# An attention and gated feed-forward layer on 8 cores: LayerNorm of the attention output placed one step later in the order of all engines

**Profiler page.** The page is one execution under the profiler, slowest core; times in us unless marked ns, Lnnn a source line. Parts: engine busy times, 40 slices in busy tenths (PEclk is TensorE's granted clock), DMA queues, the critical chain, the costliest instruction groups (busy, mean ns, idle before and its releaser), DMA issues.

```text
span 1576.4 us, 24998 instructions; the slowest of 8 cores (1568.7 to 1576.4 us)
## 1 busy us (share of the span) xinstructions
PE 1257.8 (80%) x5952; PEld 418.4 (27%) x5952; DVE 1388.1 (88%) x2338; ACT 1329.1 (84%) x1515; POOL 752.5 (48%) x840
## 2 busy tenths in 40 slices
PE   3676679869896998669898799759885899789848
PEld 2221223223231332213232233213221232223214
DVE  5699999899899899899999799889988899889974
ACT  5689989889789899889889799879988899889842
POOL 3211102695038652495135942396137851397472
PEclk9877989979898999869999999859996899989969
DMA  8999377687854344513752237412643144233632
GB/s 241 188 177 163 75 137 175 121 140 131 247 109 133 107 155 147 121 34 108 225 123 81 77 128 189 110 33 96 226 108 80 54 160 152 70 102 107 207 115 79
DMA packets 156112, 206.17 MB, mean 131 GB/s; under 512 B 123139, under 2 KB 123139, under 8 KB 143110
## 3 DMA queue, kind: packets, MB, share of 16 engines
q1 hardware_dynamic: 154438, 185.71, 41.0%
q0 software_dynamic: 1536, 18.88, 10.1%
HBM read 170.99 MB, written 37.76 MB: 132 GB/s over the span
## 4 chain that ended last, share of the span: by engine, by line
issue 31%; PE 29%; DVE 20%; POOL 11%; ACT 5%; DMA 3%; DVEq 1%; SPq 0%; POOLq 0%; ACTq 0%
PE pacc L652 21%; DVE srow L676 7%; PE sg L584 7%; DVE srow L672 6%; POOL x_r L1028 3%; ACT srow L795 2%; DVE st L694 2%; DMA wbuf<-wscr 2%; DVE st L695 2%; PE pacc L643 1%; POOL xrT L971 1%; POOL optT L1035 1%; POOL xkT L983 1%; POOL rs_t L936 1%; ACT tmp L859 1%
## 5 line engine op out<-in xcount | busy, mean ns | idle before, releaser
L795 ACT ACTIVATE srow<-srow,nm 128x2048 f32<-128x2048 f32 x404 | 808.5, 2004 | 79.4 <-DVE srow L676 78.9
L676 DVE TENSOR_SCALAR_CACHE_REDUCE srow<-sg,nm 128x1024 f32<-128x1024 f32 x404 | 506.9, 1281 | 40.7 <-PE sg L584 37.7
L584 PE MATMUL sg<-kb,qb 64*128 64x512 bf16 x2048 | 345.0, 417 | 228.6 <-DVE srow L676 97.1
L672 DVE TENSOR_SCALAR_CACHE_REDUCE srow<-sg 128x1024 f32<-128x1024 f32 x404 | 483.8, 1221 | 29.2 <-PE sg L584 22.5
L795 ACT ACTIVATE x_ln<-x_ln,nm 128x2048 f32<-128x2048 f32 x108 | 216.9, 2008 | 53.6 <-DVE x_ln L676 53.6
L652 PE MATMUL pacc<-wbuf,optT 128*128 128x512 bf16 x928 | 229.3, 392 | 1.7
L652 PE MATMUL pacc<-hT,wbuf 128*128 128x512 bf16 x768 | 199.3, 406 | 8.4 <-DMA wbuf<-wscr 3.3
L1021 POOL TENSOR_TENSOR opb<-tmp,alpha 128x512 bf16<-128x512 f32 x56 | 58.1, 1042 | 285.7 <-DVE alpha L760 219.0
L584 PEld LDWEIGHTS sg<-kb,qb 64*128 64x128 bf16 x2048 | 64.5, 96 | 480.1 <-issue 480.1
L676 DVE TENSOR_SCALAR_CACHE_REDUCE x_ln<-sg,nm 128x1024 f32<-128x1024 f32 x108 | 138.6, 1283 | 29.2 <-PE sg L584 26.6
L652 PE MATMUL pacc<-xkT,wbuf 128*128 128x512 bf16 x544 | 140.7, 405 | 22.2 <-ACT tmp L868 16.0
(11 more groups left out here) (92 smaller groups left out, 1373.5 us busy)
## 6 DMA issues: line engine op xcount, KB each, us to landing
wbuf<-wscr SPq DMA_DIRECT2D x91, 1024.0 KB, 6.2
x_r<-x_in SPq DMA_DIRECT2D x50, 512.0 KB, 8.6
out_tm<-x_r SPq DMA_DIRECT2D x64, 256.0 KB, 2.7
wscr<-wpk POOLq DMA_DIRECT2D x14, 1024.0 KB, 12.7
hscr<-kb SPq DMA_DIRECT2D x24, 256.0 KB, 8.7
x_ln<-x_in SPq DMA_DIRECT2D x8, 512.0 KB, 11.9
srow<-x_in SPq DMA_DIRECT2D x6, 512.0 KB, 17.5
srow<-wscr SPq DMA_DIRECT2D x3, 1024.0 KB, 6.0
```

Source lines behind the costliest of these rows:

```text
L584: mm = e.matmul(sg[(2 * n + ab) % 3][:, h * 512:(h + 1) * 512], qb[r0:r0 + 64, qo:qo + 128], kb[r0:r0 + 64, ko + h * 512:ko + (h + 1) * 51 ...
L672: e.tensor_scalar(s_rows(r, 0), src, 1.0, BIG, op0=OP.mult, op1=OP.min, accum_out=col).then_inc(s_row, 1)
L676: e.tensor_scalar(s_rows(r, 1), src, 1.0, nm[:, (r % 4) * 2:(r % 4) * 2 + 1], op0=OP.mult, op1=OP.min, accum_out=col).then_inc(s_row, 1)
L795: e.activation(s_full(r), s_full(r), AF.Exp, bias=nm[:, (r % 4) * 2 + 1:(r % 4) * 2 + 2], scale=-1.0, accum_out=zb[:, zc:zc + 1]).then_inc ...
```

**Timings so far.**

| what | value |
|---|---|
| median of 3 runs | 1582.63 us (1581.68 to 1582.98) |
| the profiled execution | 1577.97 us, its span 1576.4 us |
| busy: VectorE / ScalarE / TensorE / GpSimd | 88% / 84% / 80% / 48% |
| span of the 8 cores | 1568.7 to 1576.4 us |
| mean granted TensorE clock of the cores | 0.899 to 0.906 |
| VectorE score row, first half (L672) / second half (L676) | 1221 / 1281 ns each |
| ScalarE exponential of a row (L795) | 2004 ns each |
| ScalarE, normalization (L817) | 1229 ns each (median) |

**Task.**

```python
def attn(x, w_in, b_in, w_out, b_out):             # x: 16 x 2048 x 1024, 16 heads of 64
    x_proj = (x @ w_in.T + b_in).reshape(b, l, h, -1)
    q, k, v = jnp.split(x_proj, 3, axis=-1)
    att = softmax(jnp.einsum('blhd,bmhd->blmh', q, k) * scale, axis=2)
    opt = jnp.einsum('blmh,blhd->blhd', att, v).reshape(b, l, d)   # v is taken at the query's own place
    return opt @ w_out.T + b_out
def ffn(x, W_r, W_k, W_v, mu_r, mu_k):
    x_prev = jnp.concatenate([jnp.zeros((B, 1, C), x.dtype), x[:, :-1, :]], axis=1)
    xr = mu_r * x + (1.0 - mu_r) * x_prev
    xk = mu_k * x + (1.0 - mu_k) * x_prev
    r = sigmoid(xr @ W_r.T)
    return r * (square(relu(xk @ W_k.T)) @ W_v.T)
x = x + attn(layernorm(x), ...)
x = x + ffn(layernorm(x), ...)
```

**Change tried.** In `post_groups`, which places the second half of the layer for residual blocks 0 to 6, the statistics of tile `lt` go from step 12 + 2 lt to step 13 + 2 lt, and the scaling with its transpose from 14 + 2 lt to 15 + 2 lt. Nothing else in the list is moved; the mixing stays at the larger of `turn` and 15 + 2 lt. Residual block 7, placed by `last_block` and `last_stages`, stays as it is. The operations themselves are the same.

```diff
     for lt in range(4):
         for half in range(2):
             put(10 + 2 * lt + half, "grp", "O", w, half, lt)
-        put(12 + 2 * lt, "ln2", w, lt)
-        put(14 + 2 * lt, "norm", "ln2", w, lt)
+        put(13 + 2 * lt, "ln2", w, lt)
+        put(15 + 2 * lt, "norm", "ln2", w, lt)
     turn = {0: 20, 1: 20, 3: 24}.get(w, 18)
     for lt in range(4):
         put(max(turn, 15 + 2 * lt), "mixk", w, lt)
```

**Forecast.** VectorE was taken to set the pace in the output projection of windows 1 to 7. Idle time won less stall losses, 15.5 - 14, was stated as 1 to 4 us gained, giving 1580 us, range 1573 to 1591 us.

**After the run.** Faster: a run takes 0.72% less time than it did.

The changed kernel took 1568.28 us (median of 14 runs) beside 1580.62 us for the kernel before (14 runs, with later ones than those shown ahead). Ratio 0.9928, 95% interval 0.9909 to 0.9946, or 11 us faster. Of the profiled execution: 1568.36 us, its span 1566.8 us; spans of the 8 cores 1561.4 to 1566.8 us, mean granted TensorE clock 0.896 to 0.900 (before 0.899 to 0.906), so the clock is not what gained.

A forecast was written before the change was run, and what follows sets the result against it.

The forecast's parts named there:

- VectorE's idle time before the statistics: Output projection, windows 1 to 7: VectorE waits 18.4 us for GpSimd's add; some 85%, 15 to 16 us, counted as gained.
- the last tile's scale would come behind the mixing of two tiles: Residual blocks 2, 4, 5, 6: GpSimd's small scaling operations, moved to step 19, stand behind 12.5 us of mixing.
- ScalarE would stall for it: Same four blocks: ScalarE's normalization, reached near 669.5, waits for the scale ending near 675, over 5 us.
- VectorE loses about 3 us by it: VectorE runs on for about 6.5 us of rows, then loses about 3 us of ScalarE's stall, in each of three windows.
- 5 were forecast: Window 7: a loss of 5 us, as value projections also wait for ScalarE there.
- VectorE sets the pace: Output projection, windows 1 to 7: score rows plus two statistics passes per two steps bound the time; VectorE's idling is lost time.
- 15.5 - 14: Whole kernel: 15.5 us of VectorE's idle time won, less 14 us lost by the stalls, stated as 1 to 4 us gained.
- a cost of 14 us: Stall losses in four windows: 3 x 3 us, and 5 us in window 7.

**Why the prediction was wrong.**

The main cause of the 11 us gained: GpSimd starts its mixing with the token before 3.6 to 6.9 us earlier in five of the seven windows that the change touches, and in four of these 2.6 to 3.9 us of it are left when GpSimd ends its last square (of the greatest of either, window 5, 1.1 us are chance in the trace before), since its queue between the two is nearly without a gap and the other engines wait for it. (A window is one of the 8 stretches of 512 queries of a core; it has 64 steps, with one exponential of ScalarE to each, and window w holds the second half of the layer for residual block w - 1.) Two runs show it from both sides. With the change, but the mixing of residual blocks 2, 4, 5 and 6 one step later, so that the last tile's scale is made ahead of it again, the kernel was only 4 us faster than before instead of 11 (ratio 0.9976, 0.9966 to 0.9985). With 2.1 us more work for GpSimd at the start of its mixing in the kernel before, every window was about 2.1 us longer between exponentials 8 and 36, and the whole 19 us slower (ratio 1.012, 1.0104 to 1.0136).

- The prediction said that VectorE's idle time before the statistics would be saved. That was right: 18.4 us of waiting for GpSimd's add fell to nothing, and windows 1, 2 and 4 were 2.9 to 3.2 us ahead by exponential 24.
- It said that the last tile's scale would come behind the mixing of two tiles, and that ScalarE would stall for it. That was right: over 5 us forecast, 4.19 us measured in window 3. The forecast that VectorE loses about 3 us by it was right too (3.0 us from exponential 20 to 24 in windows 3, 5 and 6), and in window 7 it was 6.9 us where 5 were forecast.
- The step that failed is the one that all sums rested on: that VectorE sets the pace, so that what it idles is lost and what it saves is gained. By the windows' times that holds up to about step 20 only. The sum took VectorE's gains less its losses (15.5 - 14, which gives 1.5, stated as 1 to 4 us) and asked nowhere what the freed or lost time meets behind it. In windows 1 and 2 the 3 us were given back but for 0.1 and 0.2 us: there the mixing stands behind the last tile's scale, whose statistics are now one step later, and it started within 0.2 us of its old time. In windows 3, 5 and 6 the loss by the stall was made good instead: VectorE's rows were nearly in time again at the squares (the first of them waited 0.8 to 1.3 us), and the last square came about 3 us earlier.
- The scale's new place in GpSimd's queue, behind the mixing of two tiles, was booked as a cost of 14 us. It was the greater part of the gain: the mixing no longer waits for VectorE's last statistics (1.94 us of idle time before) and starts 5.6 to 5.9 us earlier in windows 3 and 6, of which 2.6 to 3.0 us are left at the last square. The three small scale operations (1.4 us) now stand inside the chain, and its squares wait 1.0 to 1.5 us more for the F groups. The last tile's share is shown by a run that moved its statistics and scaling alone in the same four blocks: the mixing started 3.4 us earlier.
- Window 4 (residual block 3) was right by the prediction's own reasoning: there the scale stays ahead of the mixing, and 3.5 us were gained, because its mixing waits for a projection that itself runs earlier.
- The rows for this were there before: GpSimd's timeline had almost no gap from the start of the mixing to the last square, 53 to 54 us with some 3 us of idle time, while the page had it at 48%. I went by the share of the span and the stretch of the diff, and not by the engine whose start the diff moves.

The Trainium skill, Perfetto Trace Analysis, section "Identifying the Most-Contended Engine", calls the engine with the highest occupancy the one to improve first, and its next section adds that this engine can change between regimes. By whole-span occupancy that would be VectorE at 88%. The runs here bear out the second remark: 2.1 us more work in each of seven windows, on an engine at 48%, cost 19 us.

GpSimd's lead has a limit, and window 7 shows it: the mixing starts 4.1 us earlier there, and the last square comes at its old time. Value projections stand behind ScalarE's stall in that window; TensorE waited 4.9 us for a PSUM bank and VectorE up to 7.5 us for scores, so that the first F group was late and GpSimd's first square waited 2.5 us for it (median of the cores), where it had not waited before. The pace there is no longer GpSimd's. That this wait is what takes the time is read from the trace; no run had this window's stall alone removed. The run without the stall in any window had window 7 0.4 us shorter than before, with the change it is 0.2 us longer.

**What to carry to other kernels.**

Before a placement is priced on the busiest engine, follow the work behind the stretch: find where each engine's queue runs without a gap, and ask when the change lets that run begin. Time won ahead of such a run is kept only if its first operation starts earlier. Time that another engine loses beside it is made good as long as that engine is back before the run needs it: the 3 us of windows 3, 5 and 6 left a wait of some 1 us, the 6.9 us of window 7 ate the gain. An order change is to be checked on every engine for what it now stands ahead of: the last tile of a series often wants another place than the others, as here, where its statistics and scaling at the old steps in residual blocks 0 and 1 made windows 1 and 2 each 1.8 us shorter again; the ratio of the whole was 0.9905 beside 0.9928, with intervals that overlap.

**What the runs showed of the hardware that was not expected.**

Steps and waits repeat closely from core to core and from run to run: 2.04 us of GpSimd work and a gap of 0.14 us put in came out as 2.1 to 2.2 us in six windows, as medians of the eight cores.

The mean granted TensorE clock of the cores stayed at 0.896 to 0.906 in the profiled executions of both kernels, and hides what a stall does to it. In window 7 of the kernel after (core 7) the granted clock was 1.00 from 1375 to 1382 us, and eight matmuls of 512 columns took 1.90 us; TensorE then waited 4.87 us for ScalarE, the granted clock from 1382 to 1388 us was 0.52, about the lower of its two levels (1.2 GHz of 2.4), and the next eight took 3.59 us. On that core the lower clock makes 1.7 us of what the stall cost, on top of the wait.
